# A DLRM tower: one-hot tiles compared with a column instead of an immediate

**Profile.** One profiled execution on the slowest core, in us unless ns is written; L12 is line 12 of the kernel. 1 busy time (PEld: TensorE's weight loads), 2 busy tenths in 40 slices (PEclk: granted clock), 3 DMA queues, 4 the chain that ended last, 5 costly groups with the idle time before them and its releaser, 6 DMA issues.

```text
span 396.5 us, 8752 instructions
## 1 busy us (share of the span) xinstructions
PE 359.1 (91%) x3088; PEld 353.6 (89%) x3088; DVE 193.1 (49%) x518; ACT 162.3 (41%) x300; POOL 274.6 (69%) x279
## 2 busy tenths in 40 slices
PE   0656697999999999999999999999999999997977
PEld 0655697999999999999999999998999989996966
DVE  1469247674437740774267443774077533733032
ACT  2352366336433634255523643363524542253412
POOL 4777777777777777777777777777777777773000
PEclk9969599999999999999999999999999999998889
DMA  6999332533244322532253324432252125213020
GB/s 190 230 236 280 88 93 62 128 98 98 63 112 114 96 54 78 156 85 61 66 121 102 98 63 112 111 95 57 65 153 53 46 66 125 84 53 71 12 62 1
DMA packets 46978, 39.04 MB, mean 98 GB/s; under 512 B 33463, under 2 KB 39855, under 8 KB 46963
## 3 DMA queue, kind: packets, MB, share of 16 engines
q1 hardware_dynamic: 36220, 18.77, 19.1%
q0 software_dynamic: 8704, 17.84, 17.6%
q10 hardware_dynamic: 2038, 2.23, 2.3%
HBM read 33.06 MB, written 5.76 MB: 98 GB/s over the span
## 4 chain that ended last, share of the span: by engine, by line
POOL 57%; issue 19%; PE 9%; SPq 7%; DMA 6%; ACT 1%; POOLq 0%; DVE 0%; ACTq 0%
POOL rows L391 57%; SPq L288 5%; PE gram L712 4%; DMA hot_ids<-ids 3%; PE lookup L677 2%; DMA pair_products<-stage 1%; DMA inter<-pair_products 1%; DMA rows<-tbl,idx 1%; PE lookup L693 1%; PE lookup L736 0%; SPq L366 0%; PE lookup L737 0%; PE lookup L738 0%; POOLq L165 0%; SPq L314 0%
## 5 line engine op out<-in xcount | busy, mean ns | idle before, releaser
L391 POOL DMA_INDIRECT rows<-tbl,idx x272 | 273.8, 1007 | 86.3 <-issue 81.7
L677 PE MATMUL lookup<-hot,table_high 125*128 125x256 f32 x576 | 149.4, 298 | 17.7 <-DVE table_low L556 13.1
L551 DVE TENSOR_SCALAR hot<-hot_rows 128x512 fp32r<-128x512 f16 (+1 forms) x320 | 109.4, 409 | 102.8 <-PE lookup L677 93.6
L677 PE MATMUL lookup<-hot,table_low 125*128 125x256 f32 x576 | 145.6, 291 | 0.0
L677 PEld LDWEIGHTS lookup<-hot,table_high 125*128 125x128 f32 x576 | 115.0, 200 | 19.5 <-issue 13.1
L677 PEld LDWEIGHTS lookup<-hot,table_low 125*128 125x128 f32 x576 | 115.0, 200 | 0.0
L712 PE MATMUL gram<-emb 128*108 128x104 f32 x1024 | 102.7, 262 | 1.4 <-DVE emb L279 0.9
L712 PEld LDWEIGHTS gram<-emb 128*108 128x108 f32 x1024 | 101.6, 179 | 2.0 <-issue 2.0
L455 ACT COPY stage<-gram 108x416 f32<-108x416 f32 x128 | 64.7, 505 | 38.2 <-PE gram L712 38.2
L276 ACT COPY emb<-lookup 128x512 f32<-128x512 f32 (+1 forms) x40 | 21.8, 544 | 103.4 <-PE lookup L677 103.4
L693 PE MATMUL lookup<-ident,rows 128*128 128x128 f32 x272 | 38.4, 277 | 12.3 <-ACT emb L279 9.6
(11 more groups left out here) (73 smaller groups left out, 276.8 us busy)
## 6 DMA issues: line engine op xcount, KB each, us to landing
pair_products<-stage SPq DMA_DIRECT2D x28, 175.5 KB
rows<-tbl,idx POOLq DMA_INDIRECT x272, 2.6
raw<-tbl SPq DMA_DIRECT2D x5, 448.0 KB
hot_ids<-ids SPq DMA_DIRECT2D x8, 256.0 KB, 3.3
inter<-pair_products SPq DMA_DIRECT2D x16, 117.0 KB
raw<-tbl ACTq DMA_DIRECT2D x4, 448.0 KB
hot_ids<-ids SPq DMA_DIRECT2D x8, 192.0 KB
hot_ids<-ids SPq DMA_DIRECT2D x8, 128.0 KB, 3.4
```

Source lines behind the costliest of these rows:

```text
L391: nc.gpsimd.indirect_dma_start(rows[h][:, n * EMBED:(n + 1) * EMBED], None, tables[f], bass.IndirectOffsetOnAxis(idx[:, tile, f:f + 1], ax ...
L551: nc.vector.tensor_scalar(hot[:, k, 0:n, :], hot_rows[:, first:first + n, :], float(k), None, ALU.is_equal).then_inc(hot_made, 1)
L677: last = nc.tensor.matmul(lookup[fill % LOOKUP_BANKS][:, n * SLAB:(n + 1) * SLAB], part[t][:, k * EMBED:(k + 1) * EMBED], hot[0:ROW_PARTS, ...
```

**Old kernel.**

- median of the timed runs: 396.16 us
- the profiled execution: time, span: 398.29 us, 396.5 us
- PE busy: 359.1 us (91%)
- DVE busy: 193.1 us (49%), of it one-hots (L551) 109.4 us
- POOL busy: 274.6 us (69%), of it 272 gathers (L391) 273.8 us, mean 1007 ns
- idle of POOL before gathers, put down to issue: 81.7 us
- one-hots 128x512 / 128x256, mean of one: 431 / 322 ns
- DVE copy 128x512 f32 from PSUM, mean of one: 681 ns
- DVE subtraction 128x512 f32, one instance: 691 ns
- the chain that ended last, share of the gathers' line: 57%

**Reference program.**

```python
e = jnp.stack([tbl_0[ids[:, 0]], ..., tbl_25[ids[:, 25]]], axis=1)
combined = jnp.concatenate([dense_features[:, None, :], e], axis=1)
interactions = jnp.einsum('bfd,bgd->bfg', combined, combined)
interactions_flat = interactions[:, iu, ju]          # upper triangle, 351 pairs
z = jnp.concatenate([dense_features, interactions_flat], axis=1)
h = jnp.concatenate([z, dense_features], axis=1)
h = jnp.maximum(h @ W_top1 + b_top1, 0.0)
h = jnp.maximum(h @ W_top2 + b_top2, 0.0)
y = h @ W_top3
```

**Change tried.** A tile of 128 x 8 numbers, chunk_number, holds 0 to 7 in each partition. GpSimd writes it once at the start, with an iota between the two set-up instructions that stand before the gathers. VectorE waits for it once, and all 320 compare instructions take their number from a column of this tile, one value in each partition, and no longer from the instruction itself. Shapes, types, order and waits of everything else stay.

```diff
+BY_COLUMN = range(len(UNITS))
...
+        chunk_number = sb("chunk_number", [128, ROW_CHUNKS], f32)
...
+        chunk_number_made = sem("chunk_number_made")
...
             nc.gpsimd.iota(minus_first_row[:, :], pattern=[[1, 1]], base=0, channel_multiplier=-ROW_CHUNKS,
                            allow_small_or_imprecise_dtypes=True).then_inc(minus_first_row_made, 1)
+            nc.gpsimd.iota(chunk_number[:, :], pattern=[[1, ROW_CHUNKS]], base=0, channel_multiplier=0,
+                           allow_small_or_imprecise_dtypes=True).then_inc(chunk_number_made, 1)
             nc.gpsimd.memset(ident[:, :], 0.0).then_inc(ident_zeroed, 1)
...
                     nc.vector.tensor_scalar(hot[:, k, 0:n, :], hot_rows[:, first:first + n, :],
-                                            float(k), None, ALU.is_equal).then_inc(hot_made, 1)
+                                            chunk_number[:, k:k + 1] if u in BY_COLUMN else float(k), None,
+                                            ALU.is_equal).then_inc(hot_made, 1)
...
+            dve.wait_ge(chunk_number_made, 1)
             make_hot(FIRST, 0)
```

**Effect.** Slower: a run takes 3.5% more time than it did.

The kernel takes 411.50 us with the change (four runs, 406.32 to 413.70), against 396.01 us before; the ratio is 1.0347 (95% interval 1.0250 to 1.0445). It is slower by some 14 to 15 us, outside the range of the prediction. The profiled execution is the longest of the four, 413.70 us with a span of 411.9 us; it counts as a slow run, and the ratio is that of the other three.

What follows compares the result with a forecast made beforehand. The prediction took PE and POOL as almost level, with POOL's gathers setting the pace from about 240 us. It added 1 us, mainly for held-up gathers, to 396.2 us, giving 397.2 us, between 394 and 405.

Steps and rivals of the forecast that it cites:

- POOL's gathers set the pace: Whole kernel: PE catches up with the gathers at about 240 us; from there POOL sets the pace, 44 us a slab.
- The price on DVE: Each compare on DVE: fetching a column was estimated to cost 30 to 80 ns; no row prices it.
- The case that the prediction named as the strongest for a clear loss: DVE compares lose their double rate, some 600 ns each: 2 us a slab beyond POOL's pace, some 410 us; no own chance.
- PE's waits for one-hots: Unit 1's one-hots, 0.33 us of slack a slab: PE stalls 0 to 0.3 us a slab, mostly absorbed.
- The extra iota: At the start, ahead of gathers that wait for their indices anyway: about 0.1 us.
- what DVE's pace does to the gathers: Gathers beside compares: stretches 15% longer make one or two more gathers a slab pay 0.15 us, about 1 us in all.

**Why the prediction was wrong.**

The prediction was 397.2 us, and the kernel took 411.5 us. That POOL's gathers set the pace was right: their share of the chain that ended last rose from 57% to 70%.

- **The price on DVE was right.** The prediction gave a column 30 to 80 ns a compare, as an estimate that no row priced. A compare takes 3.30 / 8 = 412 ns in place of 354, 58 ns more, and it did not go to the 600 ns at which the prediction put a lost double rate. The case that the prediction named as the strongest for a clear loss, some 410 us because compares go to 600 ns, came near the time and was wrong in its mechanism.
- **PE's waits for one-hots were right.** The prediction had PE stall for 0 to 0.3 us a slab where the one-hots come just in time. PE loses about 0.2 us there, and its waits for one-hots add up to 4.0 us, 4.5 before. The extra iota takes 129 ns.
- **The step that failed is what DVE's pace does to the gathers.** The prediction priced a gather beside compares at 0.15 us over one alone (1.09 against 0.94), whatever the pace of the compares, and let the longer rows of compares catch one or two more gathers in a slab: 0.2 us a slab, which it put at 1 us in all, though eight slabs of it make 1.6. Instead the gathers in a row of compares became longer themselves: mostly 1.18 to 1.28 us, in the first slab up to 5.04. The gathers' busy time grew by 19.3 us, the last one ended 19.4 us later, and 15.4 us of that reached the end, because the gathers are the chain that sets it.
- **The main cause is the step from one compare to the next, which the column moves to a bad value.** A gather with its issue takes 1.25 us alone. In a row of compares the two fall into step, so that one gather takes a whole number of steps: with the column 4 of 396 ns (1.58 us), before 3 of 335 and one, held up itself, of 394 (1.39 us). The runs that show it have no column in a compare: immediates with a one-element copy behind each compare have the same step of 396 ns, gathers of up to 1.28 us beside them in the later slabs, and take 406.6 us, 11 us over the kernel before; with two copies the step is 457 ns, a gather takes 3 of them (1.37 us), and the kernel takes 395.7 us, as before the change. The column with one copy behind each compare has that step too and takes 397.3 us. More work for DVE goes both ways here, with the step.
- **One run broke the rule.** With the column and two copies, a step of about 520 ns, it was the compares that gave way, every second one, and PE waited for one-hots (415.3 us); the rule of whole steps had forecast 403 to 409 us by longer gathers, and missed that.
- **The time goes with the gathers.** Over the kernels in which PE doesn't lack one-hots, a gather's mean of 1007 to 1017 ns goes with 395.6 to 397.3 us (the kernel before, the column with one copy, immediates with two), 1030 ns with 401.1 (the column in the first slab alone), 1045 and 1048 ns with 406.6 and 407.5 (immediates with one copy, the column in PSUM), and 1078 ns with 411.5.
- **About a third came from the first slab.** With a column there alone the kernel took 401.1 us, 5.5 us over the kernel before (1.7 to 7.4 by its interval), and the first slab had a few gathers of 2.1 to 3.6 us. Why these are so long stays open: the step alone doesn't make them, as in the first slab of the two runs at 457 ns there are gathers of 2.2 to 3.1 us too.

The Trainium skill, SBUF — State Buffer, section "Who interferes with whom", says that GpSimd and a VectorE instruction in a two-port mode share a pair of SBUF ports as an exclusive lock, and that whoever issues first has it for the whole instruction. The traces agree that each holds the other up: with the column and two copies a compare took 0.69 us in place of 0.47 while the gathers stayed at 0.95. They differ for a gather's whole length: before the change a gather of 1.09 us held a compare for some 60 ns only, so a gather and several compares go on side by side, and the measurement decides. That the compares run in such a mode is inferred, not traced.

The Trainium skill, SBUF — State Buffer, section "A bandwidth-pool intuition that's wrong (but worth ruling out)", says that the one held out is blocked until about 115 ns behind VectorE's end. In the changed kernel a gather of 1.67 us ended at 266.88, a row of compares at 266.76, so 120 ns behind. It is 0.14 us before the change (a gather that ended at 250.28, a compare at 250.14) and about 0.06 behind a one-element copy (250.14 and 250.08, with the column and one copy).

Open is whether the change costs more than immediates with one copy at the same step: the medians are 411.5 and 406.6 us, but the intervals of the ratios overlap (1.0250 to 1.0445, and 1.0242 to 1.0370). The changed kernel's trace has gathers that seem to miss one or two turns (1.67 and 2.07 us, which with the issue are 5 and 6 steps of 396 ns) and, in the first slab, ones that miss many; both are rarer with the copy and with the column in PSUM (407.5 us, with one bank fewer for the self products). What happens inside a gather between its start and its end, no trace shows; that the lock is taken several times in one is inferred from its length.

**To carry to other kernels.**

Where GpSimd issues gathers back to back and sets the pace, an instruction of VectorE must be priced by what it does to the gathers beside it, not by VectorE's own idle time. Compare the gather's period (here 1.25 us) with the step of the row of instructions beside it. In these runs just over a whole number of steps was the bad place (3.1 steps of 396 ns), just under it the good one (2.7 steps of 457 ns); at 2.4 steps of 520 ns the rule failed, as the compares gave way. To move the step, even by a useless copy, is a cheap test of such a coupling.

**What was not expected.**

- More work on VectorE made the kernel faster: with a copy of one element behind each compare with a column it took 397.3 us in place of 411.5, with a second copy behind each immediate compare 395.7 in place of 406.6.
- With a step of about 520 ns it was the compares that were stretched, to two in 1.25 us, and gathers ran as if alone (972 ns on average); PE then starved for one-hots and the kernel took 415.3 us.
- A copy of one element takes 142 ns by itself and only 60 ns of a row (396 - 335): as much as the column adds to a compare.
